# Two copies of each head's operands, and a shorter lead of the row maxima over the scores

## The diff under test

Each head is loaded twice, into partitions 0 to 49 for the scores and 64 to 111 for the maxima, in one of two buffers instead of one of four places; the tiles keep their size. The score copy has its own loads, waits and semaphores. LEAD goes from 64 to 52.

```diff
-STACKS = 4
+STACKS = 2
-LEAD = 64
+LEAD = 52
-def stack_rows(h, first, count):
-    base = HALF * (h % 2) + first
-    return slice(base, base + count), h // 2 % 2
+def score_rows(h, first, count):
+    return slice(first, first + count), h % STACKS
+def max_rows(h, first, count):
+    return slice(HALF + first, HALF + first + count), h % STACKS
+def stack_count(h):
+    return STACK_SEM * (h // STACKS + 1) + (DIRECT_SEM - STACK_SEM if h % STACKS == 0 else 0)
...
         sp.wait_ge(ql_done, GROUPS // 2)
-        place_stack(sp, part, 0, q_st, 0, stack_landed)
+        place_stack(sp, part, 0, q_st, 0, max_rows, max_landed[0])
         store_parts(sp, 0)
+        place_stack(sp, part, 0, q_st, 0, score_rows, score_landed[0])
         sp.wait_ge(parts_written[0], 16 * 4)
-        load_stack(sp, parts_d, q_st, k_st, 1, stack_landed)
+        load_stack(sp, parts_d, q_st, k_st, 1, max_rows, max_landed)
+        load_stack(sp, parts_d, q_st, k_st, 1, score_rows, score_landed)
...
-        place_stack(pool, part, 1, k_st, 0, [key_placed])
+        place_stack(pool, part, 1, k_st, 0, max_rows, max_key_placed)
+        place_stack(pool, part, 1, k_st, 0, score_rows, score_key_placed)
...
-            if h >= STACKS:
-                sp.wait_ge(score_ps, 2 * UNIT * (h - STACKS + 1))
-            load_stack(sp, parts_d, q_st, k_st, h, stack_landed)
+            load_stack(sp, parts_d, q_st, k_st, h, max_rows, max_landed)
+        def load_score_head(h):
+            sp.wait_ge(score_ps, 2 * UNIT * (h - STACKS + 1))
+            load_stack(sp, parts_d, q_st, k_st, h, score_rows, score_landed)
...
-            if u % 2 == 0 and u // 2 + 2 < NHEADS:
+            if u % 2 == 1 and u // 2 + 2 < NHEADS:
                 load_head(u // 2 + 2)
...
+            if u % 2 == 0 and u > 0 and u // 2 + 1 < NHEADS:
+                load_score_head(u // 2 + 1)
...
-                             start=True, stop=True, tile_position=(HALF * (h % 2), 0)).then_inc(max_ps, 1)
+                             start=True, stop=True, tile_position=(HALF, 0)).then_inc(max_ps, 1)
...
+            if s % (2 * UNIT) == 0:
+                pe.wait_ge(score_landed[h % STACKS], stack_count(h))
...
-                             start=True, stop=True, tile_position=(HALF * (h % 2), 0)).then_inc(score_ps, 1)
+                             start=True, stop=True, tile_position=(0, 0)).then_inc(score_ps, 1)
```

More of the change, by code:

```diff
@@ L68, in added_by, with load_stack @@
     return 16 * sum(ROW_TILES[i] for i in range(b % 2, b + 1, 2))
-def stack_rows(h, first, count):
-    base = HALF * (h % 2) + first
-    return slice(base, base + count), h // 2 % 2
-def load_stack(sp, parts_d, q_st, k_st, h, landed):
+def score_rows(h, first, count):
[4 more added lines that the diff above has]
+    return STACK_SEM * (h // STACKS + 1) + (DIRECT_SEM - STACK_SEM if h % STACKS == 0 else 0)
+def load_stack(sp, parts_d, q_st, k_st, h, place, landed):
     for dst, first, src in ((q_st, 0, parts_d[0, h, 0:1].to_broadcast([2, DK, SEQ])),
@@ L82, in load_stack, with place_stack @@
                             (k_st, 2 * DK, parts_d[1, h, 0:1])):
-        rows, buf = stack_rows(h, first, 2 * DK if first == 0 else DK)
+        rows, buf = place(h, first, 2 * DK if first == 0 else DK)
         sp.dma_start(dst[rows, buf, :].bitcast(F32), src).then_inc(landed[h % STACKS], 16)
-def place_stack(queue, part, w, dst, h, landed):
+def place_stack(queue, part, w, dst, h, place, landed):
     b, heads = h // HEADS, slice(DK * (h % HEADS), DK * (h % HEADS) + DK)
     for n, ij in enumerate(PRODUCTS):
-        rows, buf = stack_rows(h, DK * n, DK)
+        rows, buf = place(h, DK * n, DK)
         queue.dma_start(dst[rows, buf, :].bitcast(F32), part[w][ij[w]][heads, b, :].bitcast(F32)
-                        ).then_inc(landed[h % len(landed)], 16)
+                        ).then_inc(landed, 16)
 def setup_programs(nc, ctx, io, parts_d, keep, stacks, vh, bank):
@@ L99, in setup_programs @@
     (ident, tri, ones, rank, bg_b, wg, b_all, exponent, runs, tok, trash, slotpos, steps512, lower, blocks) = keep
-    (q_st, k_st, stack_landed) = stacks
+    (q_st, k_st, score_landed, max_landed) = stacks
     def sb(name, shape, dt=F32):
@@ L144, in setup_programs @@
     parts_written = [sem(f"parts_written{b}") for b in range(BATCH)]
-    ones_landed, key_placed = sem("ones_landed"), sem("key_placed")
+    ones_landed, max_key_placed, score_key_placed = sem("ones_landed"), sem("max_key_placed"), sem("score_key_placed")
     x_t = x.rearrange("b (n p) d -> p (b n) d", p=P)
@@ L220, in setup_gpsimd @@
             for i in range(MROWS):
-                rows, buf = stack_rows(h, ROWS + i, 1)
+                rows, buf = score_rows(h, ROWS + i, 1)
                 pool.dma_start(k_st[rows, buf, :].bitcast(F32).rearrange("a (c s) -> a c s", s=P), one_rows[:]
@@ L404, in turn_biases @@
                             ).then_inc(b_cols, 1)
-    done = dict(xt=xt_done, q=ql_done, k=kl_done, v=v_done, b_all=ball_done, parts=parts_written, ones=ones_landed, key=key_placed)
+    done = dict(xt=xt_done, q=ql_done, k=kl_done, v=v_done, b_all=ball_done, parts=parts_written, ones=ones_landed, max_key=max_key_placed, score_key=score_key_placed)
     return (setup_sync, setup_gpsimd, setup_scalar, setup_vector, setup_tensor), (turn_biases, store_parts), done
@@ L651, in max_block @@
             if s % (2 * UNIT) == 0:
-                direct = DIRECT_SEM - STACK_SEM if h % STACKS == 0 else 0
-                pe.wait_ge(stack_landed[h % STACKS], STACK_SEM * (h // STACKS + 1) + direct)
+                pe.wait_ge(max_landed[h % STACKS], stack_count(h))
             if s == 0:
-                pe.wait_ge(done["key"], DIRECT_SEM)
+                pe.wait_ge(done["max_key"], DIRECT_SEM)
                 pe.wait_ge(done["xt"], GROUPS)
@@ L661, in max_block @@
             q = UQ * half + P * c
-            rows, buf = stack_rows(h, 0, ROWS)
+            rows, buf = max_rows(h, 0, ROWS)
             nc.tensor.matmul(ps_m[s % 3][:], q_st[rows, buf, q:q + P], k_st[rows, buf, 512 * j:512 * j + 512],
-                             start=True, stop=True, tile_position=(HALF * (h % 2), 0)).then_inc(max_ps, 1)
+                             start=True, stop=True, tile_position=(HALF, 0)).then_inc(max_ps, 1)
         def score_block(s):
@@ L673, in score_block @@
             if s == 0:
+                pe.wait_ge(done["score_key"], DIRECT_SEM)
                 pe.wait_ge(done["q"], GROUPS)
@@ L679, in score_block @@
             q = UQ * half + 512 * j
-            rows, buf = stack_rows(h, 0, ROWS + MROWS)
+            rows, buf = score_rows(h, 0, ROWS + MROWS)
             nc.tensor.matmul(ps_s[s % 3][:], k_st[rows, buf, P * t:P * t + P], q_st[rows, buf, q:q + 512],
-                             start=True, stop=True, tile_position=(HALF * (h % 2), 0)).then_inc(score_ps, 1)
+                             start=True, stop=True, tile_position=(0, 0)).then_inc(score_ps, 1)
         def value_products(k):
@@ L1444, in block_kernel @@
                 sb("lower", [P, EXPERTS, EXPERTS]), sb("blocks", [P, BLOCKS]))
-        stacks = (sb("q_st", [P, STACKS // 2, SEQ], F32R), sb("k_st", [P, STACKS // 2, SEQ], F32R),
-                  [ctx.enter_context(nc.semaphore(f"stack_landed{i}")) for i in range(STACKS)])
+        stacks = (sb("q_st", [P, STACKS, SEQ], F32R), sb("k_st", [P, STACKS, SEQ], F32R),
+                  [ctx.enter_context(nc.semaphore(f"score_landed{i}")) for i in range(STACKS)],
+                  [ctx.enter_context(nc.semaphore(f"max_landed{i}")) for i in range(STACKS)])
         scratch = (parts_d, sorted_d, acc_d, y_d, w_d, b_d)
```

## The computation

```python
xn = layernorm(x) * gamma + beta
q = (xn @ Wq + bq); k = (xn @ Wk + bk); v = (xn @ Wv + bv)      # split into 8 heads
scores = einsum('bhsd,bhtd->bhst', q, k) / sqrt(16)
p = softmax(scores, axis=-1)
att = einsum('bhst,bhtd->bhsd', p, v)
x = x + (att reshaped and summed over groups of 8)
x = x + moe(layernorm(x))     # top 2 of 8 experts, silu(x @ W1 + b1) * (x @ W0 + b0) @ W2 + b2
```

## Baseline

| what | before |
|---|---|
| median of 3 runs | 1054.47 us (1050.79 to 1063.02) |
| the profiled execution, its own time | 1055.82 us |
| its span | 1053.8 us, mean granted clock 0.944 |
| PE busy | 968.7 us (92%) |
| DVE busy | 900.4 us (85%) |
| ACT busy | 731.5 us (69%) |
| chain that ended last | PE 61%, DVE 23%, issue 5%, DMA 4%, ACT 3%, SPq 2% |
| DMA moved | 126.31 MB, mean 120 GB/s |
| score matmul L681, maximum matmul L663 | 458 and 488 ns each, 1024 of each |
| DVE reduction L932 | 681 ns each, 1024 |

### Profiler output for the unedited kernel

The page is one execution under the profiler, slowest core; times in us unless marked ns, Lnnn a source line. Parts: engine busy times, 40 slices in busy tenths (PEclk is TensorE's granted clock), DMA queues, the critical chain, the costliest instruction groups (busy, mean ns, idle before and its releaser), DMA issues.

```text
span 1053.8 us, 21074 instructions
## 1 busy us (share of the span) xinstructions
PE 968.7 (92%) x7491; PEld 468.1 (44%) x7491; DVE 900.4 (85%) x2102; ACT 731.5 (69%) x1367; POOL 285.9 (27%) x341
## 2 busy tenths in 40 slices
PE   4899899999999999999999999999999989999970
PEld 3543333433333343343334334333434767777870
DVE  6898879999989999998999999999921887787874
ACT  6406768788768878876887887787787656666650
POOL 3301111351323035133212512202110354444431
PEclk9856979999989999997999999999999999999995
DMA  4535602242332233233133222302140468766766
GB/s 127 149 96 168 188 30 72 113 102 79 116 75 69 88 106 104 62 114 82 66 107 93 92 62 84 72 2 84 32 152 1 147 210 291 230 198 225 238 223 249
DMA packets 64998, 126.31 MB, mean 120 GB/s; under 512 B 16150, under 2 KB 39390, under 8 KB 59262
## 3 DMA queue, kind: packets, MB, share of 16 engines
q1 hardware_dynamic: 52942, 94.71, 29.7%
q0 software_dynamic: 10400, 29.05, 7.9%
q10 hardware_dynamic: 1552, 1.23, 0.4%
HBM read 71.62 MB, written 52.20 MB: 118 GB/s over the span
## 4 chain that ended last, share of the span: by engine, by line
PE 61%; DVE 23%; issue 5%; DMA 4%; ACT 3%; SPq 2%; POOL 0%; DVEq 0%; POOLq 0%
PE bank L681 23%; PE bank L694 20%; DVE blockmax L932 15%; PE bank L739 5%; PE bank L740 4%; PE bank L741 4%; PE bank L663 2%; DVE hid L1258 1%; SPq L559 1%; DVE hid_l L1266 1%; ACT xs L244 1%; PE bank L711 1%; DMA k_st<-partk 1%; DMA x_in<-y_scratch 1%; DMA b_sb<-b_scratch 1%
## 5 line engine op out<-in xcount | busy, mean ns | idle before, releaser
L839 ACT ACTIVATE probs<-bank 128x512 f32<-128x512 f32 x1024 | 560.4, 596 | 192.9 <-PE bank L681 146.3
L932 DVE TENSOR_REDUCE blockmax<-bank 128x1 f32<-128x512 f32 x1024 | 638.3, 681 | 36.7 <-PE bank L663 34.6
L663 PE MATMUL bank<-k_st,q_st 48*128 48x512 f32 x1024 | 422.0, 488 | 9.2 <-DVE blockmax L932 5.5
L681 PE MATMUL bank<-q_st,k_st 50*128 50x512 f32 x1024 | 387.9, 458 | 3.2 <-DMA q_st<-m_parts 3.2
L694 PE MATMUL bank<-probs,vh 128*17 128x256 f32 x4096 | 331.4, 396 | 15.4 <-ACT o_sb L847 15.3
L681 PEld LDWEIGHTS bank<-q_st,k_st 50*128 50x128 f32 x1024 | 156.8, 190 | 220.0 <-ACT probs L839 210.4
L663 PEld LDWEIGHTS bank<-k_st,q_st 48*128 48x128 f32 x1024 | 176.0, 195 | 52.4 <-DVE blockmax L932 47.2
L694 PEld LDWEIGHTS bank<-probs,vh 128*17 128x17 f32 x4096 | 68.5, 96 | 193.3 <-ACT probs L839 110.5
L1408 POOL DMA_INDIRECT y_scratch<-y_row,to_row x82 | 85.4, 1042 | 110.2 <-DVE y_row L1300 91.9
L1398 POOL DMA_INDIRECT sorted_scratch<-x_row,slot_i x64 | 62.9, 983 | 132.5 <-DVE slot_i L1061 115.4
L877 ACT ACTIVATE hid<-bank,b_sb 128x512 f32<-128x512 f32 (+4 forms) x92 | 58.6, 637 | 53.3 <-PE bank L741 27.6
(11 more groups left out here) (207 smaller groups left out, 730.7 us busy)
## 6 DMA issues: line engine op xcount, KB each, us to landing
w_sb<-w_scratch SPq DMA_DIRECT2D x23, 1024.0 KB, 6.6
sorted_scratch<-blank SPq DMA_DIRECT2D x8, 2112.0 KB, 7.8
w_scratch<-w_hl POOLq DMA_DIRECT2D x24, 512.0 KB, 3.0
w_sb<-w_scratch SPq DMA_DIRECT2D x23, 512.0 KB, 3.7
w_raw<-in_L_ffn_W_dram POOLq DMA_DIRECT2D x24, 256.0 KB, 3.0
x_sb<-sorted_scratch SPq DMA_DIRECT2D x17, 264.0 KB, 3.6
parts_scratch<-partq SPq DMA_DIRECT2D x4, 1024.0 KB
parts_scratch<-partk SPq DMA_DIRECT2D x4, 1024.0 KB
```

Source lines behind the costliest of these rows:

```text
L663: nc.tensor.matmul(ps_m[s % 3][:], q_st[rows, buf, q:q + P], k_st[rows, buf, 512 * j:512 * j + 512], start=True, stop=True, tile_position= ...
L681: nc.tensor.matmul(ps_s[s % 3][:], k_st[rows, buf, P * t:P * t + P], q_st[rows, buf, q:q + 512], start=True, stop=True, tile_position=(HAL ...
L839: nc.scalar.activation(probs[:, g % PROBS, j, :], ps_s[s % 3][:], ACT.Exp).then_inc(probs_done, 1)
L932: vec.tensor_reduce(blockmax[:, u % 2, c, j:j + 1], ps_m[s % 3][:], AX.X, ALU.max).then_inc(max_done, 1)
```

## Timing with the edit

Slower: a run takes 5.5% more time than it did.

| | before | changed |
|---|---|---|
| median | 1058.74 us (1050.79 to 1077.31, 4 runs) | 1114.96 us (1108.48 to 1121.81, 4 runs) |
| the profiled execution, its own time | 1055.82 us | 1121.81 us |
| its span, mean granted clock | 1053.8 us, 0.944 | 1120.1 us, 0.910 |
| PE busy, DVE busy | 968.7, 900.4 us | 993.6, 902.4 us |
| DMA moved | 126.31 MB | 138.87 MB |

The ratio is 1.055 (95% interval 1.050 to 1.060): slower, and far outside the forecast range of 1045 to 1065 us.

What follows compares the result with a forecast made beforehand. The change was taken to act on the attention stage, through TensorE's order of scores and maxima and a transfer queue that decides waits. Terms -6.2 + 5 + 2 = about +1 us gave 1055 us, range 1045 to 1065 us.

Steps and rivals of the forecast that it cites:

- Twelve steps of less lead save 6.2 us if nothing waits.: Attention stage, TensorE: twelve score-only and twelve maximum-only steps become twelve double ones, saving 6.2 us if nothing waits.
- the 83.5 us of the forecast: Attention start: time at which the forecast had the scores begin in the kernel before, with a lead of 64.
- The rows of unit 0 land at 82 to 83 us.: Transfer queue at the start: maxima's rows needed by the first scores land then, though wanted at about 76 us.
- the forecast's +5 us: First scores: stall waiting for the maxima's rows of unit 0, put at 5 to 7 us.
- the 1 to 2 us for head 0's second copy: Start of the transfer queue: delay of unit 0's rows from loading head 0 twice, 1 to 2 us.
- the 4 us of backlog: Transfer queue before unit 0's rows: 4 us more of backlog from twice the loads.
- the 2 us of issuing: Transfer queue before unit 0's rows: twice the loads priced at 2 us of issuing.
- Rows of unit 2: 1 to 4 us more.: Scores at step 64: rows behind two stores of parts and a slab, twelve steps less slack, 1 to 4 us more.
- the forecast's +2 us: Step 64: the sum's term for the longer wait for unit 2's rows, given as 1 to 4 us.
- Later units have 12 us of slack, so the doubled loads cost nothing there.: Units after unit 2: rows issue in 5.3 us, land in perhaps 2, with 17 steps' slack; doubled loads cost nothing.
- strongest way to slower: Both early stalls long, each dropping the clock, fold and copy stalls apart: about 1067 us; slower by over 1%, chance 0.19.
- both early waits: Attention stage: stalls for the maxima's rows of unit 0 (5 to 7 us) and unit 2 (1 to 4 us more).

## Afterwards

### Why the prediction was wrong

The forecast was 1055 us, no change; the kernel took 1114.96 us against 1058.74, 5.5% slower. The main cause is the lead of 52 steps, and the second copy is the smaller one. With two copies and LEAD back at 64 the time was 1.2% over the kernel before; with LEAD = 52 and one copy it was 9.0% over. In the table, medians in us and in brackets the ratio to the kernel before on the same chip.

| LEAD | heads loaded once | heads loaded twice |
|---|---|---|
| 64 | the kernel before | 1077.3 (1.012) |
| 52 | 1155.5 (1.090) | 1115.0 (1.055) and 1111.0 (1.046), on two chips |

The first score came 13 us late because of the second copies: it was as late with a lead of 64, and came 4 us early with one copy and a lead of 52. The shorter lead did most of the rest in two places: TensorE waited 13.9 us at step 64 for the maxima's rows, and the middle 768 steps took 20.6 us more.

**"Twelve steps of less lead save 6.2 us if nothing waits."** The arithmetic was right and the condition was not met. TensorE reached the first score at 77.5 us, and then waited 16.4 us. With two copies and a lead of 64 it reached it at 83.8 us, so the twelve steps were worth 6.4 us at the start, and there too it waited, 11.1 us. The start before was misread: the 83.5 us of the forecast (and of the notes on the profile before) is a maximum's matmul, the first score stands at 80.8 us. The one-copy kernel with a lead of 52 had its first exponential at 77.5 us against 81.5 and still lost far more later.

**"The rows of unit 0 land at 82 to 83 us."** The mechanism was right and the terms too small: the scores began at 93.9 us. This is the forecast's +5 us, which stands for a wait of 5 to 7 us and was 16.4. Of its terms the 1 to 2 us for head 0's second copy were 9, because the parts of batch 0, which head 1's loads wait for, landed at 71 us instead of 62; the 4 us of backlog were 6.3 (the eight rows took 15.8 us to issue instead of 9.5); the 2 us of issuing were right. The granted clock, at half since 45 us, came back at 116.8 us instead of 95.4. With the second copies of heads 0 and 1 moved behind the rows the scores began at 83.0 us.

**"Rows of unit 2: 1 to 4 us more."** The wait, at step 64, grew from 3.2 to 13.9 us, and the granted clock then stayed at half for 30.7 us instead of 17.1. So the forecast's +2 us was mis-sized several times over. Those rows stand behind 4 MB of stored parts and a slab in one queue, and the shorter lead took 12 steps of their slack. The second copies are not the cause: with one copy and a lead of 52 the wait was 12.7 us, and with two copies and LEAD = 64 there was none. With the store put behind the rows the wait only moved to step 96 (12.4 us).

**"Later units have 12 us of slack, so the doubled loads cost nothing there."** True of the loads: at LEAD = 64 with two copies undisturbed units took what they took before. But it looked at transfers alone, put the later units at nothing, and so missed the largest single item, 20.6 us in the middle 768 steps. The lead also sets at which step of a unit DVE folds the maxima, that is, turns them by four small operations into the rows that the scores need: 0 and 1 with 64, 12 and 13 with 52. There, in every fourth unit, the fold meets GpSimd's subtraction in the split of the expert weights. The fold's last operation took 1.15 us instead of 0.19 in five of the six groups of 128 steps, DVE's batch statistics came on top, TensorE waited 0.39 and 0.48 us in short succession, and in four of the groups the granted clock fell to half for 6.8 to 10.2 us, and once more, 32 steps later, in one of these. With GpSimd's split put behind the layer norm's operations, some ten steps later, and nothing else, the fold was held in no group, the middle took 544.1 us instead of 561.5, and the kernel 1091.5 us. The Trainium skill, "GPSIMD Engine Reference", section "Key points", says that GpSimd shares its SBUF interfaces with VectorE and contends with VectorE instructions that have two SBUF inputs; the held operation is of that kind, and the trace agrees (1.15 us, ending with GpSimd's 1.30 us operation).

**The "strongest way to slower", 1067 us.** It named both early waits, the clock behind them, and that fold and copy stalls part company. Its list was right, its price and its chance (0.19) too low, and it lacked the neighbour that made the fold costly. The fold's new place without that neighbour cost 0.7 to 1.5 us a group of four units, read from groups with no fall of the clock: 90.2 us with the split moved against 88.7 to 89.5 before. That it comes from fold and copy stalls no longer falling together is not shown.

What is left of the 66 us between the two profiled executions: 12.4 us are a fall of the clock in the last unit that another execution of the same kernel did not have. Why exactly the clock falls at a given step stays open. Four of the five falls in the middle followed the held fold, and were gone from those steps with the split moved; but one group with the held fold kept its clock, and the kernel with the split moved had one fall without any hold.

### What to carry to other kernels

Changing how far one pass runs ahead of another changes the phase of everything tied to it: list which small operations land at which step, on every engine, and look at what stands there already. Time freed at a start is only gained if what comes next is ready; price the whole queue ahead of that transfer, including the waits of its predecessors. And a slack must be compared with the worst backlog of its queue (here 4 MB and a slab), not with the median transfer.

### What the runs showed of the hardware

- A DVE operation with two SBUF inputs and 32 columns (0.19 us) was held until GpSimd's 128x512 two-input operation ended: 1.15 us in all five cases of the changed kernel. GpSimd's operation was not slowed (1.25 to 1.31 us throughout). In the kernel before, a one-input scalar operation was held in the same way four times (up to 1.28 us), while batch statistics beside the same GpSimd operation kept their 0.47 us for two.
- The clock fell without any long pause of TensorE: from step 128 at 207.5 us to the fall at 222.6 us its idle gaps were 0.72, 0.22, 0.39 and 0.48 us. The kernel with the split moved had gaps of 0.72, 0.22 and 0.18 us there and kept 1.00. The gaps alone do not settle it: the changed kernel had the same four (0.72, 0.22, 0.39 and 0.48 us, from 398.8 to 410.7 us) in a group where the clock did not fall. The Trainium skill, "TensorE: Matmul & The Clock Gate", section "A second HAM failure mode: psum-queue depth-cycling", tells of a bf16 kernel whose clock went up and down because TensorE idled briefly and often between groups of matmuls; the trace agrees in that only short gaps stood before these falls.
- Two 512-column matmuls on opposite halves of the rows started within 10 ns of each other, on the same half 0.23 to 0.33 us apart.
- A small DMA took 0.63 us to issue from SyncE in the median, and up to 11.7 us in the changed kernel, for the first one behind head 1's eight loads of 128 and 256 KB in the same queue.
